# Token tiles that hold one segment of both batch elements, in a delta-rule attention kernel

### Which function is being tuned?

```python
B, S, D = x.shape            # x is (8, 256, 256); SEG = 64, nseg = S / SEG = 4 per batch element
def step(carry, seg):
    mem, z = carry
    qq, kk, vv = seg
    sigma_q = jax.nn.elu(qq) + 1.0
    scores = jnp.einsum('bhsk,bhtk->bhst', qq, kk) / scale      # causal inside the segment
    att_dot = jax.nn.softmax(scores, axis=-1) @ vv
    att_mem = sigma_q @ mem / (sigma_q @ z)
    sigma_k = jax.nn.elu(kk) + 1.0
    delta = vv - sigma_k @ mem / (sigma_k @ z)
    mem_new = mem + jnp.einsum('bhsk,bhsv->bhkv', sigma_k, delta)
    z_new = z + sigma_k.sum(axis=-2, keepdims=True).transpose(0, 1, 3, 2)
    att = beta * att_mem + (1.0 - beta) * att_dot
    out = att.reshape(Bsz, SEG, H * DV) @ Wo
    return ((mem_new, z_new), out)

xn = layernorm(x)
s = attention(xn)                                   # the scan above over the segments
g = silu(ffn(xn))                                   # silu(gate) * up, then down; weights lut[idx]
out = x + s * g
```

### Which lines change?

A tile of 128 tokens now holds one segment of both batch elements. An update contracts over 128 rows, with the values laid out block by block beside zeros (`v_first`, `delta1`), so that one product of 258 columns serves both batch elements. GpSimd multiplies the values by beta (`first_values`, `scaled_values`), which puts beta into the memory; ScalarE drains the queries' rows of the first two applications (`queries`), and the last application sums straight into `att` on VectorE. The output rows of a feed-forward tile then lie in another order, and `x` and the output are loaded and stored in pieces of 16 rows. Constants and small tiles are moved together.

```diff
 def rows / load_x / store (SyncE)
-                return a.rearrange("b (g t i e) d -> i t (b g) e d", t=NB, i=QB, e=RE)\
-                    [i, bass.ds(t, 1), k * P // RE:(k + 1) * P // RE].rearrange("t g e d -> (t g) e d")
+                return a.rearrange("(k u b) (s t i e) d -> i k u t s b e d", k=NP, u=2, t=NB, i=QB, e=RE)\
+                    [i, k, u, bass.ds(t, 1), seg].rearrange("t b e d -> (t b) e d")
+            def places(u, seg):
+                at = (u * TPB + seg) * BPB * RE
+                return slice(at, at + BPB * RE)
...
                     for k in range(NP):
-                        sp.dma_start(x_in[:, i * NP + k, :], rows(x, t, i, k)).then_inc(x2_loaded, 16)
+                        for u in range(2):
+                            for seg in range(TPB):
+                                sp.dma_start(x_in[places(u, seg), i * NP + k, :], rows(x, t, i, k, u, seg))\
+                                  .then_inc(x2_loaded, 16)
...
                     for k in range(NP):
-                        sp.dma_start(rows(out, t, i, k), g_out[:, i, k, :]).then_inc(stored, 16)
+                        for u in range(2):
+                            for seg in range(TPB):
+                                sp.dma_start(rows(out, t, i, k, u, seg), g_out[places(u, seg), i, k, :])\
+                                  .then_inc(stored, 16)
...
             with sp.Fori(0, NB - 1) as t:
                 store(t)
-                sp.wait_ge(stored, 16 * TPB * (t + 1))
+                sp.wait_ge(stored, 128 * TPB * (t + 1))
                 load_x(t + 1)

 GpSimd
+            def first_values(w, par, first=False):
+                pool.wait_ge(proj_out, 6 * w + 5)
+                for u in range(BPB):
+                    rows = slice(u * SEG, (u + 1) * SEG)
+                    if u == 0 and not first:
+                        pool.wait_ge(upd_done, 6 * w - 4)
+                    nc.gpsimd.tensor_tensor(v_first[rows, :, u, 0:DK], v1[rows, par, 0, :, 0:DK],
+                                            beta[rows, :].rearrange("p (h v) -> p h v", h=HU), ALU.mult)\
+                        .then_inc(first_done, 1)
...
+            def scaled_values(w, par, seg, first=False):
+                if seg == 2:
+                    pool.wait_ge(proj_out, 6 * w + 6)
+                if not first:
+                    pool.wait_ge(app_read, 6 * w + 2 * seg)
+                nc.gpsimd.tensor_tensor(vb[:, seg - 1, :].rearrange("p (h v) -> p h v", h=HU),
+                                        v1[:, par, seg, :, 0:DK],
+                                        beta[:, :].rearrange("p (h v) -> p h v", h=HU), ALU.mult).then_inc(vb_done, 1)

 ScalarE
                 def attT(h):
-                    for half in range(2):
-                        done = copy(runs(attT_hi, t, h, half), in_runs(tr[h], half))
-                    done.then_inc(attT_hi_out, 1)
+                    copy(runs(attT_hi[:, :, :], t, h), in_runs(tr[h])).then_inc(attT_hi_out, 1)
+                def queries(seg, h):
+                    for b in (1, 0):
+                        if b:
+                            act.wait_ge(half_read, 4 * u + 2 * (seg - 1) + h + 1)
+                        else:
+                            act.wait_ge(app_read, 6 * u + 6 + 2 * (seg - 1) + h + 1)
+                        rows = slice((1 - b) * SEG, (2 - b) * SEG)
+                        done = nc.scalar.activation(att_mem[rows, h, seg - 1, :], cb[h][rows, b * V1:b * V1 + DK],
+                                                    ACT.Copy, scale=r_den[rows, h, b:b + 1])
+                    done.then_inc(am_read, 1)
...
                 pt(0)
+                queries(1, 0)
+                queries(1, 1)
+                pt(1)
                 fill(2)
-                pt(1)
                 fill(3)
-                other((4, 5))
+                other((4,))
+                queries(2, 0)
+                queries(2, 1)
+                other((5,))

 VectorE
                         for b in range(BPB):
-                            if seg < 3:
-                                nc.vector.scalar_tensor_tensor(
-                                    delta1[rows_k, h, b, 0:DK], got[rows_k, b, 0:DK], r_den[rows_k, h, b:b + 1],
-                                    v1[rows_k, par, b, c, h, 0:DK], ALU.mult, ALU.subtract, reverse1=True)
-                        for b in range(BPB):
-                            done = nc.vector.scalar_tensor_tensor(
-                                att_mem[rows_q, h, b, c, :], got[rows_q, b, 0:DK], r_den[rows_q, h, b:b + 1],
-                                beta[rows_q, h * DK:(h + 1) * DK], ALU.mult, ALU.mult)
-                        done.then_inc(app_read, 1)
+                            rows = slice(b * SEG, (b + 1) * SEG)
+                            nc.vector.scalar_tensor_tensor(
+                                delta1[rows, h, b, 0:DK], got[rows, b, 0:DK], r_den[rows, h, b:b + 1],
+                                vb[rows, seg - 1, h * DK:(h + 1) * DK], ALU.mult, ALU.subtract, reverse1=True)\
+                                .then_inc(app_read if b else half_read, 1)
+                def applied_last(h):
...
+                    nc.vector.scalar_tensor_tensor(att[:, h, 3, :], cb[h][:, 0:DK], r_den[:, h, 0:1], att[:, h, 3, :],
+                                                   ALU.mult, ALU.add).then_inc(app_read, 1)
...
-                    nc.vector.tensor_tensor(att[:, h], att[:, h], att_mem[:, h], ALU.add).then_inc(att_done, 1)
+                    nc.vector.tensor_tensor(att[:, h, 1:3], att[:, h, 1:3], att_mem[:, h], ALU.add).then_inc(att_done, 1)
...
-                    for half in range(2):
-                        done = nc.vector.tensor_tensor(runs(attT_lo, t, h, half), in_runs(tr[h], half),
-                                                       runs(attT_hi[:, :, :].bitcast(fp32), t, h, half), ALU.subtract)
-                    done.then_inc(attT_out, 1)
+                    nc.vector.tensor_tensor(runs(attT_lo[:, :, :], t, h), in_runs(tr[h]),
+                                            runs(attT_hi[:, :, :].bitcast(fp32), t, h), ALU.subtract)\
+                        .then_inc(attT_out, 1)

 TensorE
-                    for kind in range(2):
-                        for b in range(BPB):
-                            src = (K_AT + 2 * kind) * SEG
-                            at = (kind * BPB + b) * P
-                            done = nc.tensor.transpose(tr[h][:, at:at + P], sig[:, par, h, b, src:src + P], ident[:, :])
+                    for k in range(3):
+                        cols = slice(k * P, (k + 1) * P)
+                        done = nc.tensor.transpose(tr[h][:, cols], sig_k[:, h, cols], ident[:, :])
...
-                        for b in range(BPB):
-                            rhs = v1[rows, par, b, 0, h, :] if seg == 0 else delta1[rows, h, b, :]
-                            done = mm(cb[h][:, b * V1:(b + 1) * V1], sig_kn[rows, h, seg // 2, b, :], rhs,
-                                      start=True, stop=True)
-                        done.then_inc(upd_done, 1)
+                            pe.wait_ge(am_read, 4 * u + 2 * (seg - 1) + h + 1)
+                        values = (v_first if seg == 0 else delta1)[:, h, :, :].rearrange("p b v -> p (b v)")
+                        mm(cb[h][:, 0:BPB * V1], sig_kn[:, h, seg, :], values, start=True, stop=True)\
+                            .then_inc(upd_done, 1)
...
+                        if seg < 3:
+                            for b in range(BPB):
+                                done = mm(cb[h][:, b * V1:(b + 1) * V1], sig[:, par, h, at + 2 * b * SEG:at + (2 * b + 2) * SEG],
+                                          mem[:, h, b, :], start=True, stop=True)
+                        else:
+                            for a in range(2):
+                                done = mm(cb[h][:, 0:V1], sig[:, par, h, (4 + 6 * a) * SEG:(6 + 6 * a) * SEG],
+                                          mem[:, h, 1 - a, :], start=a == 0, stop=a == 1)
...
-                        done = mm3(out_[:, :], gu_hi[:, m, c, cols], gu_lo[:, m, c, cols], tokens(xT_hi, c, t),
+                        done = mm3(in_b_order(out_), gu_hi[:, m, c, cols], gu_lo[:, m, c, cols], tokens(xT_hi, c, t),
```

More of the change, by code:

```diff
@@ L53, in build @@
     Z0 = 1.0 / DK
-    K_AT, K1_AT, Q_AT, Q_STEP, Q3_AT = 2, 1, 0, 5, 6
-    SIGW = (Q3_AT + 1) * SEG
+    KS, QS = 3 * P, 3 * P
+    SIGW = 12 * SEG
     EPS = 1e-5
@@ L86, in build @@
         mask_b = sb("mask_b", [P, P], bf16)
[L87 to L92, removed]
+        z_first = sb("z_first", [P, V1])
+        small = sb("small", [P, 40])
+        spare, eps_t = small[:, 0:7], small[:, 7:8]
+        r_den = small[:, 8:12].rearrange("p (h b) -> p h b", h=HU)
+        r_row = small[:, 12:16].rearrange("p (b c) -> p b c", c=CH)
+        s_negmax = small[:, 16:24].rearrange("p (h k) -> p h k", h=HU)
+        lut_bc = small[:, 24:24 + LUT]
         w_raw = sb("w_raw", [P, 3, NC * HW], fp32, attn)
```

(163 more changed lines are left out.)

61 lines of the change are left out of this document (32 added, 29 removed).

### Where does the old version spend its time?

How to read it: one execution, slowest core, us unless ns; L and a number is a source line. 1 busy time by engine, 2 the same in 40 slices (tenths; PEclk the granted TensorE clock), 3 DMA queues, 4 the chain that set the end, 5 groups by cost and what they waited for, 6 DMA issues and landing times.

```text
span 977.0 us, 19145 instructions
## 1 busy us (share of the span) xinstructions
PE 922.5 (94%) x6340; PEld 806.6 (83%) x6340; DVE 755.5 (77%) x2139; ACT 477.9 (49%) x1098; POOL 566.5 (58%) x335
## 2 busy tenths in 40 slices
PE   5989999999999999999999999999999999989997
PEld 3868878887988888888888788879888888878886
DVE  7888887889887887888788878898878888753222
ACT  4755544545354545554555445453545555532332
POOL 4896798078915793379607980779157991012223
PEclk9999999999999999999999999999999999999999
DMA  6400010000100010001000100001000000000111
GB/s 223 124 1 2 25 39 1 1 0 24 38 1 0 24 38 1 0 24 38 1 0 24 38 1 1 0 24 38 1 0 24 0 1 13 1 22 12 43 43 55
DMA packets 20697, 23.16 MB, mean 24 GB/s; under 512 B 1600, under 2 KB 18336, under 8 KB 20640
## 3 DMA queue, kind: packets, MB, share of 16 engines
q1 hardware_dynamic: 20640, 22.57, 7.2%
HBM read 15.75 MB, written 2.10 MB: 18 GB/s over the span
## 4 chain that ended last, share of the span: by engine, by line
PE 70%; DVE 19%; ACT 6%; issue 4%; DMA 0%; ACTq 0%; DVEq 0%
PE cb L1045 8%; PE cb L1055 7%; PE pj L889 7%; PE pj L891 7%; PE pj L890 7%; PE sx L889 5%; DVE attT_lo L785 4%; PE sx L891 4%; PE sx L890 4%; PE sx L935 3%; PE sx L1076 3%; PE tr L1063 3%; ACT attT_hi L393 3%; DVE sig L697 3%; PE tr L1076 2%
## 5 line engine op out<-in xcount | busy, mean ns | idle before, releaser
L347 POOL TENSOR_SCALAR hit<-idx_now,lut_bc 128x576 f32<-128x576 int32 x128 | 296.1, 2313 | 9.4
L352 POOL TENSOR_TENSOR w_acc<-w_acc,hit 128x576 f32<-128x576 f32 x128 | 182.7, 1427 | 13.1
L338 POOL TENSOR_TENSOR w_lo<-w_raw,w_hi 128x512 fp32r<-128x512 f32 x24 | 30.8, 1283 | 198.5 <-ACT w_hi L393 198.3
L393 ACT ACTIVATE v<-pj 128x512 f32<-128x512 f32 x64 | 38.4, 599 | 185.4 <-PE pj L891 185.4
L758 DVE SCALAR_TENSOR_TENSOR att_mem<-cb,r_den,beta 64x128 f32<-64x128 f32 x384 | 117.0, 344 | 4.2
L889 PE MATMUL pj<-xT_hi,w_hi 128*128 128x512 f32 x256 | 112.4, 439 | 2.3 <-DVE xT_lo L648 1.8
L386 POOL TENSOR_TENSOR hT_lo<-h_f,hT_hi 128x512 fp32r<-128x512 f32 x24 | 32.3, 1352 | 124.6 <-ACT hT_hi L393 124.6
L1055 PE MATMUL cb<-mem,sig 128*128 128x129 f32 (+1 forms) x768 | 102.9, 276 | 0.0
L891 PE MATMUL pj<-xT_hi,w_lo 128*128 128x512 f32 x256 | 102.3, 399 | 0.0
L890 PE MATMUL pj<-xT_lo,w_hi 128*128 128x512 f32 x256 | 101.2, 395 | 0.0
L1055 PEld LDWEIGHTS cb<-mem,sig 128*128 128x128 f32 (+1 forms) x768 | 89.7, 173 | 3.9
(11 more groups left out here) (132 smaller groups left out, 2361.9 us busy)
## 6 DMA issues: line engine op xcount, KB each, us to landing
idx_now<-looked SPq DMA_DIRECT2D x8, 288.0 KB, 2.4
looked<-w_acc SPq DMA_DIRECT2D x8, 288.0 KB, 2.4
xn<-in_L_attn_x SPq DMA_DIRECT2D x4, 512.0 KB, 8.8
w_raw<-in_L_attn_Wk SPq DMA_DIRECT2D x8, 256.0 KB, 2.6
w_raw<-in_L_attn_Wq SPq DMA_DIRECT2D x8, 256.0 KB, 3.2
w_raw<-in_L_attn_Wv SPq DMA_DIRECT2D x8, 256.0 KB, 3.7
xn<-in_L_attn_Wo SPq DMA_DIRECT2D x1, 2048.0 KB, 8.5
x_in<-in_L_attn_x SPq DMA_DIRECT2D x16, 128.0 KB, 2.6
```

What stands on the lines that cost most here:

```text
L347: nc.gpsimd.tensor_scalar(hit[:, k % 2, :], idx_now[:, :], float(k), lut_bc[:, k:k + 1], ALU.is_equal, ALU.mult).then_inc(hit_done, 1)
L352: nc.gpsimd.tensor_tensor(w_acc[:, :], w_acc[:, :], hit[:, k % 2, :], ALU.add).then_inc(acc_done, 1)
L393: return nc.scalar.activation(dst, src, ACT.Copy)
```

### How fast was the old version?

| what | before |
|---|---|
| device time, median of 3 runs | 981.02 us |
| profiled execution, span | 977.0 us |
| TensorE (PE) busy | 922.5 us, 94% |
| TensorE weight load (PEld) busy | 806.6 us, 83% |
| VectorE (DVE) busy | 755.5 us, 77% |
| ScalarE (ACT) busy | 477.9 us, 49% |
| GpSimd (POOL) busy | 566.5 us, 58% |
| chain that ended last | PE 70%, DVE 19%, ACT 6%, issue 4% |
| DMA issues on SyncE: size of one | w_raw 256 KB, x_in 128 KB |

### Did it help?

New time over old: 1.105, so slower.

The changed kernel takes 1084.03 us (median of 4 runs, 1081.03 to 1085.04); the kernel before, run on the same chip, takes 980.31 us. The ratio is 1.105, 95% interval 1.102 to 1.107: 103.7 us slower. The profiled execution of after spans 1083.1 us beside 977.0 us.

The account below looks back on a forecast made before the run. TensorE was taken to bound attention and SyncE's issues the feed-forward part: 981 - 28 + 49 (39 for three blocks, 10 for the end) = 1002 us, likeliest put at 1006 us, range 958 to 1058 us.

Parts of the forecast that it names:

- the price of one issue: Feed-forward part, SyncE: each 16-row DMA should cost about 0.5 us to issue, judged from weight loads every 0.48 us.
- 39 us per block: Feed-forward part: 64 issues 32 us, two landings about 5 us, result 2 us, where a block took 25.8 us.
- the size of a piece doesn't matter: SyncE's DMAs: size does not set the issue time, as 256 KB weight loads follow one another every 0.48 us.
- 64 issues + 5 + 2 us: Feed-forward block, from a first y to the next x in place: SyncE's issues, two landings 5 us, result 2 us.
- 0.7 us an issue: Feed-forward part, alternative price from four loads in 2.88 us: the kernel would be near 1050 us.
- The tail: End of the kernel, after the last store begins: 18 us with 32 issues and a landing, against 7.6, plus 10 us.
- GpSimd's values fit: Attention part: GpSimd's values, made ahead of a step, fit in the available time; no cost was added for them.
- The gain in attention: Attention part: TensorE work and TensorE waits fall, in sum minus 28 us.
- fewer transposes: Attention part, TensorE: skn transposes go from eight to six per step, a quarter of 40.0 us, 10 us saved.
- the update products: Attention part, TensorE: half as many products, 128 rows and 258 columns, each streaming twice as long; 5 us counted.
- waits given back: Attention part: half of TensorE's 29 us of waits for attT_lo (22.8) and att_mem (6.0) should go, 13 us.

### Why was the prediction wrong?

Forecast were 1006 us with a range of 958 to 1058; 1084.03 us were measured. The direction and the main cause were right; what that cause costs was put too low. The main cause of the outcome: the changed order of tokens cuts every load of x and every store of the output into eight DMAs, SyncE issues them one after the other, 64 per block at about 0.81 us each, and the feed-forward blocks go at SyncE's pace, 57.6 us instead of 25.8. With whole DMAs put back and all else of the change kept, the kernel took 964.5 us; with only the cut made in the old kernel it took 1100.2 us beside 981.15.

- **The step that failed: the price of one issue, 0.5 us.** The prediction counted 64 issues per feed-forward block, rightly, at 0.5 us each, and with them 39 us per block. In the loop they came every 0.81 us. The 0.5 us was taken from weight loads of 256 KB in the attention part, which follow one another every 0.48 us, although four loads of x in 2.88 us, the very instruction that is multiplied, gave 0.7. That the size of a piece doesn't matter was right among loads of x (with the old kernel's loads cut into 32 rows and into 16, the pieces came every 0.81 us in both), but from one kind of load to another the price could not be carried over. The trace of after has a median of 0.615 us for the load instruction itself, before 0.592 us; the weight loads take 0.39 to 0.42 us, and why they are shorter stays open. Inside SyncE's loop two register instructions stand ahead of each DMA, and the first block's loads, without them, come every 0.66 us (20.97 us for 32) instead of 0.81. At 0.81 us the prediction's own formula, 64 issues + 5 + 2 us, gives 59 us per block; 57.6 was measured. The remark that 0.7 us an issue would give about 1050 us was the better forecast, and it stood as an aside. With 0.81 us throughout, the prediction's own sum comes to about 1072 us (an estimate). The 12 us still missing are what is left of the 20.0 us wait for the looked-up weights, told below, after smaller terms that came out lower.
- **The tail and the first block.** The last store was put at 10 us more; it is 15.7 us more (23.3 us to the end against 7.6), the same mis-sized price. The first block's loads, begun at the end of the attention part, cost 2.7 us more than before and were not counted. Between the first and the last store are 173.0 us against 71.6: 101.4 us where 39 were forecast. Together 119.8 us against 49. The forecast also took all three turns before to be 25.8 us long, but the third, from store to store 949.39 to 969.37 us, took 20.0; with its own 39 us a turn it should have added 45 us there.
- **"GpSimd's values fit": failed at the end.** The prediction put GpSimd's new multiplications of the values by beta at nothing. GpSimd now finishes its look-up at 824.2 us (808.6 before), since its look-ups are parcelled out by step between these multiplications: in the last turn they took 8.6 us, and GpSimd stood idle ahead of them for about as long again. And the last attention step, which wants the looked-up weights first, is reached 33 us sooner. A slack of 31 us became a wait of 20.0 us. With whole DMAs put back, cutting seven of the last look-ups short took the kernel from 964.5 to 945.5 us. In the steady steps GpSimd's values do fit: TensorE waited for them (`v_first`) only once, 3.0 us, near the start of the attention part.
- **The gain in attention: the size came near by luck, the source was wrong.** 28 us were forecast and 33.1 us came by the last step; with the DMAs whole and the look-up cut short, the kernel is 35.7 us faster than before. Expected were 10 us by fewer transposes, 5 us by the update products, and 13 us by waits given back. Four steps in the middle went from 103.9 to 99.5 us; TensorE's busy time fell from 100.2 to 94.6 us in them, and its idle time rose from 3.7 to 4.9 us. So the work fell by 5.6 us and the waits gave nothing back: what the waits for VectorE's results gained, the wait for ScalarE's drains (9.2 us over the kernel) and for the memory sums (7.8 us) took. The merged attT_hi and attT_lo instructions were hardly shorter: attT_lo takes 1.11 us for 512 columns against 1.19 us for the pair before, attT_hi 1.11 against 1.09. The wait for attT_lo is therefore still 18.9 us of 22.8.
- **Where the TensorE work went.** The forecast found the update's products half as many and twice as long, and allowed 5 us for them. It left out what the changeover to products on half of the array's rows and back had cost. Before, the start, length, operation and count (PEld is a load of weights):

```profile
507.88 1.06 PE L1055 MATMUL cb<-mem,sig 128*128 128x129 f32 x8
508.77 0.60 PE L1063 MATMUL tr<-ident,prob 128*128 128x128 f32 x4
...
511.14 1.16 PE L1045 MATMUL cb<-delta,sig_kn 64*128 64x129 f32 x8
512.23 0.71 PE L1076 MATMUL tr<-v,prob_t 128*128 128x129 f32 x4
...
520.22 1.10 PE L1055 MATMUL cb<-mem,sig 128*64 128x129 f32 x8
...
804.67 1.18 PE L1045 MATMUL cb<-delta,sig_kn 64*128 64x129 f32 x8
805.78 0.52 PEld L1076 LDWEIGHTS sx<-v,prob_t 128*128 128x128 f32 x4
805.78 0.71 PE L1076 MATMUL sx<-v,prob_t 128*128 128x129 f32 x4
```

And after:

```profile
495.12 1.03 PE L1156 MATMUL cb<-delta,sig_kn 128*128 128x258 f32 x4
495.78 0.63 PEld L1193 LDWEIGHTS tr<-v,prob_t 128*128 128x128 f32 x4
495.99 0.61 PE L1193 MATMUL tr<-v,prob_t 128*128 128x129 f32 x4
...
503.36 1.06 PE L1172 MATMUL cb<-mem,sig 128*128 128x129 f32 x8
```

Ends of matmuls are modelled, so one reads from start to start. Eight instructions of 129 columns take 0.89 us on 128 rows (507.88 to 508.77) but 1.09 us on 64 rows (511.14 to 512.23); the four of 258 columns that replaced them take 0.87 us (495.12 to 495.99). The products on 64 rows were not slower one by one: in the trace they start every 0.11 us within the run of eight, as those on 128 rows do. The extra 0.2 us stands at the edges of the run. After the first of the eight the next started 0.21 us later (511.14, 511.36), and after the last the next kind of product started 0.20 us later (512.03, 512.23), each about 0.1 us more than inside. The weights of the product behind the run began to load only as that product started (both at 805.78), where after the change they begin 0.21 us ahead of it (495.78, 495.99). The last application, on 64 weight columns before and 128 now, shows the same: 1.03 us to the next start before, 0.82 us now.

From these spacings one can estimate where the work went, over 32 steps: some 20 us at the three updates of a step, some 7 us at the last application, some 7 us by the two transposes fewer at 0.11 us each, and some 6 us at the products of values behind the updates, which lose 0.1 us of waiting twice a step. That is about 40 us; TensorE's busy time fell by 38.2. The forecast had 10 us for the transposes and 5 us for the updates. That the late loading of weights is what makes a changeover cost 0.1 us is a reading of the trace; no run tested it.

TensorE's clock is one more effect that was not foreseen. In the changed kernel's feed-forward block from 944.73 to 1002.33 us the granted clock is a mean of 0.74, with TensorE busy for 28.9 of 57.6 us; before it was 1.00, with TensorE busy throughout. It is a result of the idle time and not its cause: with whole DMAs it is 1.00 again, and in the 57.6 us blocks TensorE was waiting anyway. The Trainium skill, "TensorE: Matmul & The Clock Gate", Part 1, says that the clock is gated according to how busy TensorE has been; these two stretches, 0.74 and 1.00, agree.

The Trainium skill, "DMA: Bandwidth & Descriptors", in "Anatomy of one DMA" says of a DMA issued by GpSimd that its fixed cost is dominated by completion, not by setup. If that alone counted for SyncE too, 32 small DMAs in flight together would cost about one landing. Measured here, on SyncE, only the landing of the last store shows (1.6 us after its issue), and the 0.81 us of each issue add up to 26 us: for a run of many DMAs the measurement decides. The Trainium skill, "Perfetto Trace Analysis", in the section on what "DMA-bound" means, names this state as one kind of it: the track of the issuing engine is solid with DMA slices, and that time is the making of descriptors, not the movement of data. The trace agrees in that 26 us of issue stand in a row while the DMA engines move only 18 to 19 GB/s.

### What carries over to other kernels?

Count the DMAs of a loop and multiply by the spacing of that same instruction in the trace, not by that of the cheapest one nearby; then compare the product with the time of one turn of the loop. Here 8 DMAs per block of 25.8 us cost nothing that shows and 64 set the pace, at unchanged bytes. And when a front engine gets faster or a helper's work is parcelled out, look for the place where the helper's last result is first needed: a slack of 31 us was used up by the gain itself and by the helper's delay.

### What did the runs show of the hardware that was not expected?

- Issuing a load of x occupies SyncE for about 0.6 us whatever its rows: medians of 0.592 us for 128 rows of 1 KB, 0.629 us for 32 rows and 0.615 us for 16 rows; the spacing inside the loop is 0.81 us for the small ones. Other DMAs on SyncE have another price: 0.39 to 0.42 us for weight loads of 256 KB, 0.50 us for the looked-up weights of 288 KB. Why is open.
- A run of eight fp32 products of 129 columns took 1.09 us on 64 of 128 rows and 0.89 us on 128 rows. Inside the run the spacing is 0.11 us in both; the difference stands where products on 64 rows and on 128 rows follow one another, about 0.1 us each way.
- Merging two copies of 256 columns with a scattered output into one of 512 saved nothing on ScalarE: a pair of attT_hi copies took 1.09 us before (from the start of the first to the end of the second), the single one takes 1.11 us.
